# Attention scores as three products of rounded parts in place of one fp32 product

### Which function is being tuned?

```python
def _L0_xattn_ref(query, key, value, Wq, bq, Wk, bk, Wv, bv, Wo, bo):
    Q = (query @ Wq.T + bq).reshape(B, Sq, HEADS, HEAD_DIM).transpose(0, 2, 1, 3)
    K = (key @ Wk.T + bk).reshape(B, Sk, HEADS, HEAD_DIM).transpose(0, 2, 1, 3)
    V = (value @ Wv.T + bv).reshape(B, Sk, HEADS, HEAD_DIM).transpose(0, 2, 1, 3)
    scores = jnp.einsum('bhqd,bhkd->bhqk', Q, K) / jnp.sqrt(jnp.float32(HEAD_DIM))
    scores = jnp.where(causal[None, None], scores, -jnp.inf)
    attn = jax.nn.softmax(scores, axis=-1)
    out = jnp.einsum('bhqk,bhkd->bhqd', attn, V)
    return out.transpose(0, 2, 1, 3).reshape(B, Sq, HIDDEN) @ Wo.T + bo

def _L0_ffn_ref(x, Wg, W1, b1, Wo, bo):
    gate_scores = jax.nn.softmax(jnp.einsum('btd,ed->bte', x, Wg), axis=-1)
    # the two best of 8 experts, their scores divided by their sum: comb
    for e in range(E):
        a, b = jnp.split(jnp.einsum('btd,hd->bth', x, W1[e]) + b1[e], 2, axis=-1)
        out = out + (jnp.einsum('bth,dh->btd', a * jax.nn.sigmoid(b), Wo) + bo) * comb[..., e:e + 1]
    return out

x = x + jnp.tanh(g_xattn[0]) * _L0_xattn_ref(_layernorm(x), ctx_1024, ctx_1024, ...)
x = x + jnp.tanh(g_ffn[0]) * _L0_ffn_ref(_layernorm(x), ...)
```

### Which lines change?

The queries and the keys are each split in two parts of type fp32r: the value rounded, and the rest. The scores become low queries by high keys, high queries by high keys and high queries by low keys, summed in PSUM. For the queries ScalarE copies each half in fp32 into a buffer and rounds that into the high part, and GpSimd subtracts for the low part. For the keys VectorE makes the low part and GpSimd spreads both parts to blocks. The second half of the first chunk's queries goes to another PSUM bank, the second chunk's statistics stand behind the first two shifts, and the second batch's blocks ahead of power(1). Buffers change places.

```diff
--- before.py
+++ after.py
@@ -120,17 +120,20 @@
         def sb_first(name, shape, dt=F32):
             return reused.enter_context(nc.sbuf_tensor(name, shape, dt))
 
-        sb_first("first_experts", [P, EXPERTS - 3, 2, KD, MT * P])
+        sb_first("first_experts", [P, EXPERTS - 4, 2, KD, MT * P])
+        k_blk1_hi = sb_first("k_blk1_hi", [P, KD, HALF_HEADS * KEYS], F32R)
+        q_copy = sb_first("q_copy", [P, KD, CHUNK])
+        k_blk1_lo = sb_first("k_blk1_lo", [P, 2 * KD, HALF_HEADS * KEYS], F32R)[:, 0:KD]
         setup_rows = sb_first("setup_rows", [P, 2048])
         xn = sb_first("xn", [P, CT, D])
-        q_t = sb_first("q_t", [P, CB, KD, CHUNK])
         x_head = sb_first("x_head", [P, KD, CHUNK])
+        q_parts = sb_first("q_parts", [P, 2, KD, CHUNK], F32R)
         w1_copy = sb_first("w1_copy", [P, 2, 512])
         v_blk2 = sb_first("v_blk2", [P, 512])[:, 0:PAIRS * PAIR_COLS].rearrange("p (g n) -> p g n", n=PAIR_COLS)
         attn = sb_first("attn", [P, 2, D])
         probs = sb_first("probs", [P, 2, 1024])
         probs_t = sb_first("probs_t", [P, 2, PAIRS, P])
-        k_blk2 = sb_first("k_blk2", [P, KD, HALF_HEADS * KEYS])
+        k_blk2 = sb_first("k_blk2", [P, KD, HALF_HEADS * KEYS], F32R)
         wkv_t = sb_first("wkv_t", [P, 2, KD * D])
         wk_t, wv_t = (wkv_t[:, n].rearrange("p (m d) -> p m d", m=KD) for n in range(2))
         reused.close()
@@ -146,7 +149,7 @@
             attn_t[:, n // 2, n % 2].rearrange("p (o n) -> p o n", o=2) for n in range(4))
         ctx_rows = setup_rows[:, 0:D]
         bv_b = setup_rows[:, D:2 * D]
-        k_t = setup_rows[:, 2 * D:2 * D + KD * BATCH * KEYS].rearrange("p (m k) -> p m k", m=KD)
+        k_hi, k_lo = (setup_rows[:, n * D:n * D + KD * BATCH * KEYS].rearrange("p (m k) -> p m k", m=KD) for n in (2, 3))
         fwo_rows = setup_rows[:, 1024:2048].rearrange("p (o n) -> p o n", o=2)
 
         ctx_t = attn[:].rearrange("p s d -> p (s d)").rearrange("p (m b h k) -> p m b h k", m=KD, b=BATCH, h=2)
@@ -173,15 +176,17 @@
         bq4 = sb("bq4", [P, KD])
 
         v_all = sb("v_all", [P, BATCH, D])
+        with nc.sbuf_tensor("k_blk2_lo", [P, KD, HALF_HEADS * KEYS], F32R) as k_blk2_lo:
+            pass
         k_wide = sb("k_wide", [P, KD * HALF_HEADS * KEYS])
-        k_blk1 = k_wide[:, 0:KD * HALF_HEADS * KEYS].rearrange("p (m n) -> p m n", m=KD)
+        k_blk = ((k_blk1_hi[:], k_blk1_lo), (k_blk2[:], k_blk2_lo[:]))
         ffn_rows = [xm[:, 0], xm[:, 1], xm[:, 0], xm[:, 1]]
         v_blk1 = sb("v_blk1", [P, PAIRS, PAIR_COLS])
 
         bo_wide = sb("bo_wide", [P, ROW])
         bo_b = bo_wide[:, 0:D]
         xs = [bo_wide[:], v_blk1[:].rearrange("p g n -> p (g n)")[:, 0:ROW]]
-        k_blk, v_blk = (k_blk1, k_blk2[:]), (v_blk1[:], v_blk2)
+        v_blk = (v_blk1[:], v_blk2)
         fbo_b = sb("fbo_b", [P, D])
         gains = sb("gains", [P, 2])
         tgain = sb("tgain", [P, 2])
@@ -260,6 +265,10 @@
             "p (i e) -> p i e", e=EXPERTS) for c in range(CHUNKS)]
         ps_count = [ps[:, 5, 64:64 + EXPERTS] if c < 2 else ps[:, 7, 64:64 + EXPERTS] for c in range(CHUNKS)]
         ps_head = ps[:, 5]
+
+        def query_bank(c, m):
+            return ps[:, 4] if (c, m) == (0, 1) else ps_head
+
         ps_p_view = ps_p.rearrange("p a (g t) -> p (a g) t", t=P)
         ps_av = ps[:, 0, 0:PAIRS * PAIR_COLS].rearrange("p (g n) -> p g n", n=PAIR_COLS)
         ps_x = [ps[:, 4 + s, 0:KD * P].rearrange("p (m t) -> p m t", m=KD) for s in range(2)]
@@ -281,6 +290,7 @@
         res_bias_ready = sem("res_bias_ready")
         x_loaded = [sem(f"x_loaded{c}") for c in range(CHUNKS)]
         w1_loaded = [sem(f"w1_loaded{s}") for s in range(3)]
+        k_lo_ready = sem("k_lo_ready")
         blocks_ready = sem("blocks_ready")
         dve_chain = sem("dve_chain")
         var_ready = sem("var_ready")
@@ -290,7 +300,9 @@
         t1_done = sem("t1_done")
         xt_ready = sem("xt_ready")
         q_done = sem("q_done")
-        q_ready = sem("q_ready")
+        q_copied = sem("q_copied")
+        q_hi_ready = sem("q_hi_ready")
+        q_lo_ready = sem("q_lo_ready")
         scores_done = sem("scores_done")
         shifted = sem("shifted")
         exp_done = sem("exp_done")
@@ -353,6 +365,8 @@
         returned_view = routed_g[0:TOP_K * TOKENS].rearrange("(t p k) h -> p t k h", p=P, k=TOP_K)
 
         SETUP_GROUPS = 12
+        QUERY_COPY_GROUP = 4 * GROUPS + 2
+        BLOCK_STEPS = 2 * KD + 2
         CONSTS = 15
 
         block = stack.enter_context(nc.Block())
@@ -382,7 +396,7 @@
                 sp.dma_start(w1_rows[W1_BUFFER[e]], w1_view[e]).then_inc(w1_loaded[W1_BUFFER[e]], 16)
 
             sp.wait_ge(setup_done, SETUP_GROUPS - 1)
-            sp.wait_ge(blocks_ready, 2 * (KD + 2))
+            sp.wait_ge(blocks_ready, 2 * BLOCK_STEPS)
             load_w1(2)
             for e in range(3, EXPERTS):
                 sp.wait_ge(w1_turned, W1_AFTER[e])
@@ -486,10 +500,17 @@
             def blocks(b):
 
                 for m in range(KD):
-                    nc.gpsimd.tensor_tensor(
-                        k_blk[b][:, m].rearrange("p (h k) -> p h k", k=KEYS),
-                        k_t[:, m, b * KEYS:(b + 1) * KEYS].unsqueeze(1).to_broadcast([P, HALF_HEADS, KEYS]),
-                        head_rows[:].unsqueeze(2).to_broadcast([P, HALF_HEADS, KEYS]), ALU.mult).then_inc(blocks_ready, 1)
+                    for part, keys in enumerate((k_hi, k_lo)):
+                        if part == 1:
+                            pool.wait_ge(k_lo_ready, m + 1)
+                        nc.gpsimd.tensor_tensor(
+                            k_blk[b][part][:, m].rearrange("p (h k) -> p h k", k=KEYS),
+                            keys[:, m, b * KEYS:(b + 1) * KEYS].unsqueeze(1).to_broadcast([P, HALF_HEADS, KEYS]),
+                            head_rows[:].unsqueeze(2).to_broadcast([P, HALF_HEADS, KEYS]), ALU.mult).then_inc(blocks_ready, 1)
+
+                if b == 0:
+                    for m in range(KD):
+                        query_rest(0, m)
 
                 pool.wait_ge(v_ready, 1)
                 nc.gpsimd.tensor_tensor(
@@ -501,6 +522,12 @@
                 nc.gpsimd.tensor_copy(v_blk[b][:, :, PAIR_DIMS:PAIR_COLS],
                                       pair_rows[:].unsqueeze(1).to_broadcast([P, PAIRS, 2])).then_inc(blocks_ready, 1)
 
+            def query_rest(c, m):
+
+                pool.wait_ge(q_hi_ready, c * KD + m + 1)
+                nc.gpsimd.tensor_tensor(q_parts[:, 1, m], q_copy[:, m], q_parts[:, 0, m].bitcast(F32),
+                                        ALU.subtract).then_inc(q_lo_ready, 1)
+
             def add_bias(c):
 
                 pool.wait_ge(xn_ready, (c + 1) * CT)
@@ -528,13 +555,17 @@
 
             pool.wait_ge(setup_ready, 7)
             blocks(0)
+            blocks(1)
             power(1)
-            blocks(1)
             pool.wait_ge(res_bias_ready, 1)
 
             for c, i in STEPS:
                 if (c, i) == (3, 3):
                     scatter(1, 0, 8)
+                if i == 2 and alive(c + 1):
+                    query_rest(c + 1, 0)
+                if i == 3 and alive(c + 1):
+                    query_rest(c + 1, 1)
                 if (c, i) in W1_HEAD:
                     w1_rest(W1_HEAD[c, i])
                 if (c, i) in W1_MIDDLE:
@@ -612,7 +643,7 @@
             nc.scalar.activation(bq4[:], bias_t[:, 0:KD], ACT.Copy, scale=HEAD_DIM ** -0.5).then_inc(setup_ready, 1)
             act.wait_ge(setup_done, 6)
             for m in range(KD):
-                last = nc.scalar.activation(k_t[:, m], ps[:, 7, m * P:(m + 1) * P], ACT.Identity,
+                last = nc.scalar.activation(k_hi[:, m].bitcast(F32R), ps[:, 7, m * P:(m + 1) * P], ACT.Identity,
                                             bias=bias_t[:, KD + m:KD + m + 1])
             last.then_inc(setup_ready, 1)
 
@@ -635,6 +666,9 @@
 
                 act.wait_ge(w1_turned, k + 1)
                 e, m, cols = k // GROUPS, k % GROUPS // 2, slice(k % 2 * 512, k % 2 * 512 + 512)
+                if k == QUERY_COPY_GROUP:
+
+                    act.wait_ge(q_lo_ready, CHUNKS * KD)
                 nc.scalar.activation(w1_hi[:, e, m, cols], ps[:, bank], ACT.Copy).then_inc(w1_hi_ready, 1)
                 if k < EARLY_GROUPS:
                     if k > 1:
@@ -648,7 +682,12 @@
 
             def queries(c, m):
                 act.wait_ge(q_done, c * KD + m + 1)
-                nc.scalar.activation(q_t[:, c % CB, m], ps_head, ACT.Identity, bias=bq4[:, m:m + 1]).then_inc(q_ready, 1)
+                if c > 0:
+
+                    act.wait_ge(q_lo_ready, (c - 1) * KD + m + 1)
+                nc.scalar.activation(q_copy[:, m], query_bank(c, m), ACT.Identity, bias=bq4[:, m:m + 1]).then_inc(q_copied, 1)
+                act.wait_ge(q_copied, c * KD + m + 1)
+                nc.scalar.activation(q_parts[:, 0, m], q_copy[:, m], ACT.Copy).then_inc(q_hi_ready, 1)
 
             def exps(h):
```

(33 more changed lines are left out.)

### What did one profiled run look like?

How to read it: one execution, slowest core, us unless ns; L and a number is a source line. 1 busy time by engine, 2 the same in 40 slices (tenths; PEclk the granted TensorE clock), 3 DMA queues, 4 the chain that set the end, 5 groups by cost and what they waited for, 6 DMA issues and landing times. The chain is left out here.

```text
span 353.0 us, 6332 instructions
## 1 busy us (share of the span) xinstructions
PE 312.8 (89%) x1642; PEld 243.2 (69%) x1643; DVE 228.8 (65%) x684; ACT 144.8 (41%) x274; POOL 132.0 (37%) x149
## 2 busy tenths in 40 slices
PE   2987999999999998596999998799999999099996
PEld 2645767768866876495777676578778788078775
DVE  2179688896995789977458575544555554157663
ACT  3444665666576364565222521323333332022221
POOL 5360244843264477271177247423333332100000
PEclk9999999999999999688799999999999999769999
DMA  5693030300030051231144346543332341488861
GB/s 171 183 372 114 0 98 23 119 2 0 3 119 2 0 192 51 82 138 55 58 166 149 99 147 231 179 134 112 118 111 92 118 134 35 132 300 235 262 201 60
DMA packets 28815, 42.31 MB, mean 120 GB/s; under 512 B 3499, under 2 KB 23415, under 8 KB 28792
## 3 DMA queue, kind: packets, MB, share of 16 engines
q1 hardware_dynamic: 19712, 25.29, 23.4%
q0 software_dynamic: 4656, 12.66, 10.3%
q10 hardware_dynamic: 4424, 4.08, 3.4%
HBM read 26.21 MB, written 17.65 MB: 124 GB/s over the span
## 5 line engine op out<-in xcount | busy, mean ns | idle before, releaser
L1564 PE MATMUL ps<-w_parts,xs_hi 128*128 x312 | 95.2, 409 | 4.6 <-issue 2.6
L1564 PEld LDWEIGHTS ps<-w_parts,xs_hi 128*128 128x128 f32 x312 | 57.1, 191 | 18.3 <-issue 7.4
L514 POOL TENSOR_TENSOR w_parts<-w_copy,w_parts 128x512 fp32r<-128x512 f32 x24 | 33.2, 1385 | 63.0 <-ACT w_copy L643 63.0
L1564 PE MATMUL ps<-w_parts,xs_lo 128*128 x156 | 49.4, 398 | 0.0
L752 ACT ACTIVATE sig<-ps 128x512 f32<-128x512 f32 x39 | 23.3, 598 | 43.9 <-PE ps L1564 43.9
L522 POOL DMA_INDIRECT routed_x<-xm,place_id x32 | 33.5, 1047 | 9.3 <-issue 8.7
L563 POOL DMA_INDIRECT routed_g<-k_wide,return_id x20 | 19.4, 971 | 45.3 <-DVE return_id L1153 44.0
L1564 PEld LDWEIGHTS ps<-w_parts,xs_lo 128*128 128x128 f32 x156 | 29.9, 192 | 6.6
L746 ACT ACTIVATE xs_hi<-ps 128x256 fp32r<-128x256 f32 x39 | 15.0, 384 | 46.5 <-PE ps L1554 42.0
L1620 PE MATMUL ps<-fwo_t,sig 128*128 128x256 f32 x128 | 31.9, 395 | 0.0
L563 POOL DMA_INDIRECT routed_g<-qo_t,return_id x19 | 18.7, 982 | 35.1 <-DVE return_id L1153 34.0
(11 more groups left out here) (208 smaller groups left out, 539.3 us busy)
## 6 DMA issues: line engine op xcount, KB each, us to landing
w_rows<-routed_g SPq DMA_DIRECT2D x16, 512.0 KB, 4.9
w_rows<-in_L_ffn_W SPq DMA_DIRECT2D x7, 1024.0 KB, 5.6
bo_wide<-routed_x SPq DMA_DIRECT2D x20, 130.0 KB
v_blk<-routed_x SPq DMA_DIRECT2D x19, 130.0 KB
x_all<-in_x SPq DMA_DIRECT2D x4, 512.0 KB, 7.7
out<-qo_t ACTq DMA_DIRECT2D x16, 128.0 KB, 3.6
routed_x<-w_rows ACTq DMA_DIRECT2D x8, 130.0 KB, 2.7
setup_rows<-in_L_ffn_W SPq DMA_DIRECT2D x1, 1024.0 KB, 5.5
```

What stands on the lines that cost most here:

```text
L514: nc.gpsimd.tensor_tensor(w1_lo[:, e, m, cols], w1_copy[:, k % 2], w1_hi[:, e, m, cols].bitcast(F32), ALU.subtract).then_inc(w1_lo_ready, 1)
L1564: last = nc.tensor.matmul(bank, xpart[:, s, d], wpart[:, bass.ds(e, 1), d, w].rearrange("p o n -> p (o n)"), start=(k == 0 and d == 0), st ...
```

### How fast was the old version?

| | us |
|---|---|
| median of 3 runs | 356.18 |
| lowest to highest | 355.68 to 358.53 |
| the profiled execution: time, span of the profile | 354.73, 353.0 |
| TensorE busy (matmul) | 312.8 |
| VectorE busy | 228.8 |
| ScalarE busy | 144.8 |
| GpSimd busy | 132.0 |
| TensorE busy from 75 to 105 us | 29.49 |
| TensorE busy from 105 to 137 us | 31.77 |
| mean granted clock of TensorE, share of full speed | 0.961 |

### What was expected?

TensorE was taken to bound the attention stage. Cheaper products gain 4.8 us, borders lose 1.5 and the moved statistics 1.0: -2.3 us in sum, which gives 353.9 us, range 350.5 to 357.5.

### What happened to the run time?

The edit cost 1.4% of the run time.

The changed kernel takes 361.4 us, median of 4 runs (360.46 to 362.99), beside 355.93 us for the kernel before (4 runs). The ratio is 1.0144, with an interval of 1.0093 to 1.0195: slower by 5.5 us, where 2.3 us less had been forecast. The profiled execution of it took 362.99 us with a span of 361.2 us; it is longer than the median, so the traces are 8.2 us apart and the medians 5.5.

What follows compares the result with a forecast made beforehand.

Steps and rivals of the forecast that it cites:

- TensorE is the limit in the attention stage: Attention stage, 45 to 75 us: TensorE sets the pace, busy 28.79 of 30 us, VectorE 25.37, ScalarE 19.35.
- A score half gets 0.18 us cheaper: Attention scores: three fp32r products take 0.68 us, not 0.86; 5.8 us over 32 halves, 4.8 where TensorE limits.
- TensorE's queued work covers the chain from the query copy to the low part, but for 0.5 us a border: Chunk borders: queued TensorE work hides most of the added rounding and subtraction; 0.5 us uncovered each, 1.5 in all.
- The moved statistics cost 1.0 us at the start: Second chunk's statistics, moved behind the first two shifts, where VectorE holds TensorE back: 1.0 us lost.
- the added key blocks run beside slack: GpSimd: twice as many key blocks run beside slack, with no cost in the sum.
- The strongest way to the other side: New chunks: GpSimd's in-order queue delays scores 2 us on six halves, about 363 us; slower by over 1%: 0.09.

### Why was the prediction wrong: the gain was sized too high, the low parts come late at the borders, and GpSimd's added work opens a hole at the start?

The forecast was 353.9 us (350.5 to 357.5), the sum of 4.8 us gained by cheaper products, 1.5 us lost at the borders of chunks and 1.0 us at the start. Measured were 361.4 us. The main cause is the new chain from the queries to their low parts. At each border of chunks the scores wait until ScalarE has copied and rounded the queries and GpSimd has subtracted. Those waits sum to 4.1 us in the trace of the changed kernel, and one of them is followed by a stretch at half the clock. Without the wait for the low parts the kernel went from 361.4 to 358.9 us (ratios 1.0144 and 1.0100, with intervals that overlap); with the second chunk's statistics back in their old place in both, from 362.2 (ratio 1.0197) to 358.5 (1.0087), 3.9 us by the ratios, with intervals apart. The second cause is the added work on GpSimd at the start, which moves its first bias addition beside a long VectorE operation. It is worth about 2.2 us once the borders are mended: with most of that addition cut as well, 358.5 us became 356.2 (intervals 1.0056 to 1.0119 and 0.9987 to 1.0062, so this size is less sure).

Point by point:

- **TensorE is the limit in the attention stage: right.** It was busy for 28.79 of 30 us, and what held it up came out in the time.
- **A score half gets 0.18 us cheaper: wrong by a factor of two.** It was sized as three products at the experts' steady step of 0.23 us, 0.68 in all. Measured is 0.78, because the step from the first product to the second takes 0.31; beside 0.86 that is 0.08 us a half and 2.6 us over 32, not 5.8. The steady step of a long row of equal products was taken for the price of a group of three. The trace of the kernel before shows that longer step too, where two of the experts' products follow transposes:

```profile
195.94 0.72 PE L1564 MATMUL ps<-w_parts,xs_hi 128*128 x2
...
196.50 0.63 PE L1564 MATMUL ps<-w_parts,xs_lo 128*128 x2
```

  These two take 0.56 us from start to start, not 0.46. In a kernel whose first product read the same high queries as the second, the step was 0.32 us all the same (118.55 to 118.87), so a change of the queries between the two is not the reason. That the weight load of the second product sets the first step (it begins 0.08 us after the first product and takes 0.19) is an argument; it was not tried.
- **Even that gain was lost again.** With the waits for low parts, the moved statistics and most of the first bias addition all taken away the kernel took 356.24 us, level with the kernel before (0.9987 to 1.0062), and its tiles were 0.8 us late at the second as at the sixteenth (by the start of ScalarE's copy of a tile's transposed probabilities, in the traces of both). Some tiles gain 0.15 to 0.2 us (from 0.83 us late at the ninth to 0.67 at the tenth), but the last tile of a chunk gives it back (from 0.46 to 1.01 at the eighth, from 0.67 to 0.98 at the twelfth). ScalarE has one more pass of 0.63 us for each half of the queries, and behind it TensorE waits for ScalarE's other copies. From 46 to 137 us that kernel shows these waits of TensorE (us in total, times, longest one); the last three lines are the whole list of the kernel before:

```profile
PE ps L1376 <- ACT x_head L639: 1.1, 2, 0.5
PE ps L1484 <- ACT wkv_t L719: 0.7, 2, 0.5
PE ps L1310 <- DVE xm L882: 0.6, 2, 0.3
PE ps L1417 <- ACT w_copy L680: 0.6, 1, 0.6
PE ps L1467 <- ACT probs_t L706: 0.6, 2, 0.3
PE ps L1467 <- issue: 0.3, 1, 0.3
PE ps L1492 <- ACT attn_t L714: 0.3, 1, 0.3
...
PE ps L1329 <- ACT x_head L605: 0.7, 2, 0.4
PE ps L1372 <- ACT w_copy L643: 0.4, 1, 0.4
PE ps L1441 <- ACT attn_t L672: 0.3, 1, 0.3
```

  The first list sums to 4.2 us and the second to 1.4. The 2.8 us between them are more than the cheaper products save over all 32 halves (2.6). That ScalarE's extra pass is what lengthened the waits for its copies was not tried by itself.
- **TensorE's queued work covers the chain from the query copy to the low part, but for 0.5 us a border: the step that failed.** The lengths were right (copy 0.69, rounding 0.63, subtraction 1.26 us). They were not laid against the work that TensorE has between the last query product and the score: 2.7 us of chain beside 1.4 us of work, which leaves the 1.40 us that it waits. Four such waits (0.45, 1.40, 1.09, 1.16) make 4.1 us, beside 1.5 forecast. The first chunk's halves wait for their low parts too (1.07 and 0.54 us, before 22 us), but the hole at the second tile swallows that: this tile was 3.8 us late with these waits and 3.7 without.
- **The moved statistics cost 1.0 us at the start, and the added key blocks run beside slack: the first about right in size but not in its way, the second wrong.** The moves in order alone, in the kernel before, cost 1.4 us (ratio 1.004, 1.0011 to 1.0069). The trace of that kernel shows how: GpSimd waits for the late statistics, and so its first bias addition slides beside VectorE's fold of the experts' weights (one 128x2040 subtraction, on which the next scores' shift hangs). In the changed kernel, putting the statistics back brought nothing (362.2 us), as what the forecast called slack does the same by itself: GpSimd has twice the key blocks and two subtractions to do first, and so comes to that addition at 27.5 us and not at 24.5. TensorE waits 4.1 us there, beside 1.4 in the kernel before. With the addition cut to 8 columns the fold took 2.27 us in place of 4.10, and the wait of the second tile's transposes was 1.5 us.
- **The clock was not in the sum.** Behind its waits TensorE runs at half the clock for some us: from 34 to 38 us the granted clock was 0.50, and from 126 to 128 us again. The second stretch shows its price: eight projection products took 2.94 us in place of 1.89. It is also the likely reason why cutting the first bias addition alone gained nothing (361.2 us): in the execution that was traced the low clock then came at the first border, from 54 us on, and from the fourth tile to the fifth 4.3 us were lost, where the changed kernel lost 1.0 behind the same waits.
- **The strongest way to the other side had the place right and the mechanism wrong.** It put 2 us on each of six halves, 12 us in all, because GpSimd's in-order queue would hold the low parts back. The scores did wait at four of the six, for 0.45 to 1.40 us. But GpSimd's queue did not hold them: at each of the four its subtraction began 0.08 us after the rounding had ended (at 53.45 us, after 1.08 us of idling). The chain was long by itself, 2.7 us. That the time came near the 363 us of this rival is in part luck, as the start had its share in it.

Two of the edits also leave parts of the work out (the product with the low queries, the first chunk's bias), so the 356.2 us is an account of the loss and not a kernel to use.

### What carries over to other kernels?

Before a gain on the limiting engine is counted, lay each new chain of other engines beside the work that this engine has queued between the two ends of the chain, at the place with the least of it. An engine with idle time is no free place for work if its queue is in order: what it does next moves too, here a bias addition that slid beside a long operation of VectorE. And take the price of a short group of products from the first step too, not only from the steady step of a long row.

### What did the runs show of the hardware?

VectorE's fold of the experts' weights (a subtraction, two inputs in SBUF, 128x2040) and GpSimd's bias addition (two inputs in SBUF, 128x1024) hardly get work done at the same time. The instructions in the timeline of the kernel before, and then of the changed kernel at two places:

```profile
24.54 2.39 POOL L508 TENSOR_TENSOR x_all<-x_all,bo_wide 128x1024 f32<-128x1024 f32 x1
25.97 3.11 DVE L1054 TENSOR_TENSOR w_rows<-w_rows 128x2040 f32<-128x2040 f32 x1
...
27.54 2.36 POOL L535 TENSOR_TENSOR x_all<-x_all,bo_wide 128x1024 f32<-128x1024 f32 x1
27.93 4.10 DVE L1093 TENSOR_TENSOR w_rows<-w_rows 128x2040 f32<-128x2040 f32 x1
...
82.93 2.27 DVE L1093 TENSOR_TENSOR w_rows<-w_rows 128x2040 f32<-128x2040 f32 x1
83.01 3.33 POOL L541 TENSOR_TENSOR w_parts<-w_copy,w_parts 128x512 fp32r<-128x512 f32 x1 [0.77 <-ACT w_copy L677]
```

In the first two pairs GpSimd was first. There, and in the changed kernel with the statistics put back, the fold ends 2.1 to 2.2 us after the addition does (29.08 beside 26.93, 32.03 beside 29.90, 31.81 beside 29.67), and alone it takes 2.27 (in the changed kernel with the addition cut to 8 columns). So nearly all of its work is done after the addition has ended, whichever part of it overlapped. In the last two lines VectorE was first: its fold took 2.27 us, and GpSimd's subtraction, which takes 1.27 us elsewhere, took 3.33 and ended 1.14 us after the fold. The Trainium skill, "SBUF — State Buffer", section "Who interferes with whom", says that a VectorE instruction with two SBUF inputs contends with a GpSimd instruction that reads SBUF, for a shared read interface, and its section "SBUF: two separate sides" calls it an exclusive lock that the first holds for the whole instruction. The trace agrees within 0.15 us.

The granted clock does not follow from the length of the last wait alone. The kernel before waited 1.38 us before its second tile's transposes, and the clock stayed at 1.00; in the changed kernel with the first bias addition cut to 8 columns the wait was 1.49 us, and the clock from 30 to 34 us was 0.58. Likewise the waits of about 0.45 and 1.40 us at the first border were followed by 1.00 in the changed kernel and by 0.50 from 56 us in the one with that addition cut. What decides it was not settled here.
